# Feed-forward of a decoder layer on one core: the next pair's tiles are turned between the two down products, gamma's operation stops waiting for the power, and the last output tile is stored in two halves

## The chip, the core and the metric

The kernel runs on one core of a Trainium2 chip. The metric is the time of one execution in microseconds of the device. TensorE (PE) multiplies, VectorE (DVE), ScalarE (ACT) and GpSimd (POOL) do the elementwise work, and SyncE (SP) issues the loads and stores. The engines run beside each other and wait for each other through semaphores.

## The reference, cut to what matters

The layer is self attention, cross attention and a feed-forward block, each on a layer-normed input and each added to the residual. There are 8 tiles (batches) of 128 rows by 512 columns. Only the feed-forward block is touched by the change:

```
def _layernorm(x, gamma, beta):
    mu = jnp.mean(x, axis=-1, keepdims=True)
    var = jnp.var(x, axis=-1, keepdims=True)
    return (x - mu) * jax.lax.rsqrt(var + LN_EPS) * gamma + beta
logits = jnp.einsum('bsh,he->bse', hidden_states, gate_w)
routing_weights, selected_experts = jax.lax.top_k(logits, K)
h = jax.nn.relu(jnp.einsum('bsh,hi->bsi', hidden_states, up_w)) ** 2
shared_out = jnp.einsum('bsi,ih->bsh', h, down_w)
x_latent = jnp.einsum('bsh,hl->bsl', hidden_states, fc1_w)
expert_out = jnp.einsum('bsl,lm->bsm', x_latent, expert_w)
moe_out = expert_out * jnp.sum(routing_weights, axis=-1, keepdims=True)
routed_out = jnp.einsum('bsl,lh->bsh', moe_out, fc2_w)
return _layernorm(shared_out + routed_out, ln_gamma, ln_beta)
```

Its input is the layer-normed residual, and the residual is added to its result.

## The kernel before

The order on each engine is written out by hand: each engine has its own program, and each step waits on counting semaphores. Every float32 product is made of three products of a high and a low part (`split3`, lines 223 to 225), so each operand of a matmul exists twice: ACT copies the high part (names that end in h), DVE subtracts it from the source for the low part (names that end in l).

The feed-forward works on pairs of tiles, so there are four pairs; the first three run in a loop (`Fori`), the last one, `last`, stands behind it without what prepares a next pair. For a pair `c`, TensorE does in this order: the gate product (lines 1054 and 1055, from X3h and X3l, the transposed normed input), the product with fc1 (into LTh, LTl), eight up products (into hr, hq, and then HBh, HBl), the product with fc2 for both tiles (F2h, F2l), then `turn_x3(c + 1)`, which transposes the next pair's two normed tiles xn3 into banks 2 and 3 (line 928, four transposes for each tile), and then the two down products of 24 matmuls each, one for each tile t (DNh, DNl with HBh, HBl, into banks 6 and 7).

```
if not last:

    pe.wait_ge(c_v_h, 4 * c + 2)
    turn_x3(c + 1)

pe.wait_ge(b_g_w, ffn_ready(NF - 1))
pe.wait_ge(b_v_x, NB * XKV + 1)
for t in range(2):

    for m in range(IC):
        if t == 0 and m % 2 == 0:
            pe.wait_ge(c_v_h, 4 * c + m // 2 + 1)
```

`turn_x3` waits for each xn3 tile (`c_v_xn`), which DVE writes (line 1652) in the midst of the same pair's hidden layer, with the power -1/2 of the variance from POOL (`inv_std`, line 576). The transposed tiles are copied out as X3h by ACT (`x3_hi`) and X3l by DVE (`x3_lo`). The next pair's gate product waits for both (`c_v_x`).

Behind the down product of a tile, DVE adds the two parts (line 1764, yy), takes its statistics (`norm_stats`, lines 1410 to 1414: mv holds mean and variance, var_eps the variance for the power), subtracts the mean and multiplies by gamma (line 1768; here "gamma's operation"), then multiplies by rstd and adds xb, the residual plus beta, to give yo (line 1773). SP stores yo of a tile (line 477). POOL works out rstd from var_eps (line 576, here "the power").

Of the kernel before, what the change touches and what calls it, by code (L numbers as in the profile page):

```python
# [29 lines left out]
ALU = mybir.AluOpType  # L30
# [4 lines left out]
NB = 8  # L35
D = 512
# [12 lines left out]
KEYS = 2 * P  # L49
# [14 lines left out]
def decoder_layer(nc, x, ctx, s_wq, s_wk, s_wv, s_wo, x_wq, x_wk, x_wv, x_wo, gate_w, up_w, down_w,  # L64
                  fc1_w, fc2_w, expert_w, gamma, beta, rope, out):
    with ExitStack() as stack:
# [24 lines left out]
        rstd = sb("rstd", "C", 1.375, [1])  # L91
# [114 lines left out]
        yy = sb("yy", "WO", 16, [2, D])  # L206
        yo = sb("yo", "WO", 20, [2, D])
        xb = sb("xb", "WO", 24, [2, D])
# [49 lines left out]
        ld_gate, c_ld, c_out = sem("ld_gate"), sem("c_ld"), [sem("c_out0"), sem("c_out1")]  # L258
# [7 lines left out]
        c_g_r, c_g_xb = sem("c_g_r"), sem("c_g_xb")  # L266
# [99 lines left out]
        def _(sp):  # L366
# [102 lines left out]

            sp.sem_inc(c_out[0], 16)  # L470
            sp.sem_inc(c_out[1], 16)
            with sp.Fori(0, NB // 2) as c:
                for t in range(2):

                    tile = sp.snap(2 * c + t)
                    sp.wait_ge(c_v_n, 6 * c + 3 * t + 9)
                    sp.dma_start(out[tile], yo[:, t, :]).then_inc(c_out[t], 16)
            sp.wait_ge(c_out[0], 16 * (NB // 2) + 16)
            sp.wait_ge(c_out[1], 16 * (NB // 2) + 16)


        @block.gpsimd
# [139 lines left out]
        def _(pe):  # L622
# [300 lines left out]
            def turn_x3(c):  # L923

                for t in range(2):
                    pe.wait_ge(c_v_xn, 2 * c + t + 1)
                    for kc in range(KC):
                        op = pe.transpose(bank[2 + t][:, kc * P:(kc + 1) * P], xn3[:, t, kc * P:(kc + 1) * P],
                                          ident[:])
                    op.then_inc(c_pe_x, 1)  # L930
# [117 lines left out]
            def pair(c, last):  # L1048

                pe.wait_ge(c_v_x, 2 * c + 2)  # L1050
                pe.wait_ge(c_v_y, 2 * c + 1)

                for kc in range(KC):
                    pe.matmul(bank[0][:, 0:KEYS], GT[:, kc, :], X3h[:, kc, :], start=kc == 0, stop=False)
                    op = pe.matmul(bank[0][:, 0:KEYS], GT[:, kc, :], X3l[:, kc, :], start=False, stop=kc == KC - 1)
                op.then_inc(c_pe_g, 1)

                pe.wait_ge(c_v_y, 2 * c + 2)
                for m in range(LC):
                    for kc in range(KC):  # L1060
                        op = split3(pe, bank[1][:, m * KEYS:(m + 1) * KEYS], F1h[:, kc, m * P:(m + 1) * P],
                                    F1l[:, kc, m * P:(m + 1) * P], X3h[:, kc, :], X3l[:, kc, :], kc == 0, kc == KC - 1)
                op.then_inc(c_pe_l, 1)


                for n in range(IC // 2):
                    for mm in range(2):
                        m = 2 * n + mm
                        for kc in range(KC):
                            op = split3(pe, bank[2 + n][:, mm * KEYS:(mm + 1) * KEYS], UPh[:, kc, m * P:(m + 1) * P],  # L1070
                                        UPl[:, kc, m * P:(m + 1) * P], X3h[:, kc, :], X3l[:, kc, :],
                                        kc == 0, kc == KC - 1)
                    op.then_inc(c_pe_h, 1)
                    if n == 0:
                        pe.wait_ge(c_a_g, c + 2)
                        for t in range(2):
                            op = pe.transpose(bank[0][:, KEYS + t * P:KEYS + (t + 1) * P],
                                              lgT[:, t * P:(t + 1) * P], ident[:])
                        op.then_inc(c_pe_gt, 1)
                pe.wait_ge(c_v_l, c + 1)  # L1080


                pe.wait_ge(c_v_r, c + 1)
                for t in range(2):

                    for kc in range(LC):
                        op = split3(pe, bank[t][:], LTh[:, kc, t * P:(t + 1) * P], LTl[:, kc, t * P:(t + 1) * P],
                                    F2h[:, kc, :], F2l[:, kc, :], kc == 0, kc == LC - 1)
                    op.then_inc(c_pe_y, 1)
                if not last:  # L1090

                    pe.wait_ge(c_v_h, 4 * c + 2)
                    turn_x3(c + 1)

                pe.wait_ge(b_g_w, ffn_ready(NF - 1))
                pe.wait_ge(b_v_x, NB * XKV + 1)
                for t in range(2):
# [4 lines that stand above are left out]
                        op = split3(pe, bank[6 + t][:], HBh[:, m, t * P:(t + 1) * P], HBl[:, m, t * P:(t + 1) * P],  # L1102
                                    DNh[:, m, :], DNl[:, m, :], m == 0, m == IC - 1)
                    op.then_inc(c_pe_y, 1)

            with pe.Fori(0, NB // 2 - 1) as c:
                pair(c, False)
            pair(NB // 2 - 1, True)


# [264 lines left out]
        def _(dve):  # L1375
# [279 lines left out]
            def x3_lo(c):  # L1655
                for t in range(2):
                    dve.wait_ge(c_a_x, 2 * c + t + 1)
                    lo(X3l[:, :, t * P:(t + 1) * P], bank[2 + t][:].rearrange("p (k n) -> p k n", k=KC),
                       X3h[:, :, t * P:(t + 1) * P]).then_inc(c_v_x, 1)
# [68 lines left out]
            def pair(c, last):  # L1728
                dve.wait_ge(c_a_l, c + 1)
                lo(LTl[:].rearrange("p m n -> p (m n)"), bank[1][:],  # L1730
                   LTh[:].rearrange("p m n -> p (m n)")).then_inc(c_v_l, 1)
                for n in range(IC // 2):
                    dve.wait_ge(c_a_hr, 4 * c + n + 1)

                    dve.scalar_tensor_tensor(out=hq[:, n % 2, :], in0=bank[2 + n][:], scalar=0.0, in1=hr[:, n % 2, :],
                                             op0=ALU.max, op1=ALU.mult).then_inc(c_v_h2, 1)
                    dve.wait_ge(c_a_h, 4 * c + n + 1)
                    lo(HBl[:, 2 * n:2 * n + 2, :].rearrange("p m n -> p (m n)"), hq[:, n % 2, :],
                       HBh[:, 2 * n:2 * n + 2, :].rearrange("p m n -> p (m n)")).then_inc(c_v_h, 1)
                    if n == 1:  # L1740

                        dve.wait_ge(c_pe_gt, c + 1)
                        halves = bank[0][:, KEYS:2 * KEYS].rearrange("p (t s n) -> p t n s", t=2, n=NE)[:, :, :, 0:2]
                        dve.tensor_reduce(logits[:], halves, AX.X, ALU.add)
                        dve.drain()
                        for t in range(2):
                            dve.max(top8[:, t, :], logits[:, t, :])
                        dve.drain()
                        dve.tensor_tensor(route[:], top8[:, :, 0], top8[:, :, 1], ALU.add).then_inc(c_v_r, 1)
                    if not last and n in (0, 2):  # L1750

                        norm_stats(x_res[:, 2 * c + 2 + n // 2, :], c_v_st)
                        ln3(c + 1, n // 2, 4 * c + 3 + n // 2)
                for t in range(2):

                    dve.wait_ge(c_pe_y, 4 * c + 1 + t)
                    dve.tensor_scalar(yr[:, t, :], bank[t][:], route[:, t:t + 1], None, ALU.mult).then_inc(c_v_y, 1)
                if not last:
                    x3_lo(c + 1)
                for t in range(2):  # L1760

                    dve.wait_ge(c_pe_y, 4 * c + 3 + t)
                    dve.wait_ge(c_v_y, 2 * c + 3 + t)
                    dve.tensor_tensor(yy[:, t, :], yr[:, t, :], bank[6 + t][:], ALU.add)
                    norm_stats(yy[:, t, :], c_v_st)
                    dve.wait_ge(c_g_r, 4 * c + t + (3 if last else 5))

                    dve.scalar_tensor_tensor(out=yy[:, t, :], in0=yy[:, t, :], scalar=mv[:, 0:1], in1=gam[:],
                                             op0=ALU.subtract, op1=ALU.mult).then_inc(c_v_n, 1)
                    dve.wait_ge(c_v_n, 6 * c + 3 * t + 7)  # L1770
                    dve.wait_ge(c_g_xb, 2 * c + t + 1)
                    dve.wait_ge(c_out[t], 16 * c + 16)
                    dve.scalar_tensor_tensor(out=yo[:, t, :], in0=yy[:, t, :], scalar=rstd[:], in1=xb[:, t, :],
                                             op0=ALU.mult, op1=ALU.add).then_inc(c_v_n, 2)


            dve.sem_inc(c_v_y, 2)
# [47 lines left out]
```

## Time and profile before

| what | value |
|---|---|
| time, median of 3 runs | 1031.45 us (1030.69 to 1032.15) |
| profiled execution, its own time | 1030.99 us |
| span of the profile | 1029.3 us |
| outside the span | 1.69 us |
| share of TensorE in the chain that ended last | 85% |

The span is what the profiler recorded from the first to the last instruction; what is outside of it does not change with the order inside. All times in the sections below are microseconds from the start of that span.

### The profile page before, as it was taken

Reading aid. Unit: us, or ns where it says so; the run is one execution under the profiler, and the core shown is the slowest. Engines: PE = TensorE matmul, PEld = TensorE weight load, DVE = VectorE, ACT = ScalarE, POOL = GpSimd, SP = SyncE. Lnnn points to the kernel's source line nnn. Section 1 sums busy time; section 2 is a strip of 40 time slices with the busy share of each in tenths; the row PEclk is TensorE's granted clock in tenths of the full one; section 3 lists DMA queues with packets and bytes.
Section 4 is the critical chain, followed back from the end, with each engine's and each line's share of the span. In section 5 each row is a group of like instructions: output and inputs, shape, how many; then the busy total and the mean of one; then the engine's idle time right before and its main releaser. Section 6 shows DMA issues by size and latency. Waiting matters only on the chain.

```text
span 1029.3 us, 15828 instructions
## 1 busy us (share of the span) xinstructions
PE 1014.7 (99%) x5624; PEld 850.2 (83%) x5624; DVE 641.6 (62%) x1303; ACT 523.7 (51%) x1591; POOL 384.0 (37%) x369
## 2 busy tenths in 40 slices
PE   8999999999999999999999999999999999999997
PEld 7777777777888888888888888888888888888986
DVE  6888888887435655556555556555546667555554
ACT  5766666666524645445455446545436557422111
POOL 3645544444233533324433225433217346311110
PEclk9999999999999999999999999999999999999999
DMA  9310011104651221202212103121112223000000
GB/s 341 110 42 22 21 42 42 42 21 144 182 164 54 73 60 43 92 22 69 65 41 73 62 21 92 42 81 33 62 41 83 68 86 101 16 19 20 20 21 21
DMA packets 70105, 68.38 MB, mean 66 GB/s; under 512 B 3984, under 2 KB 53904, under 8 KB 70032
## 3 DMA queue, kind: packets, MB, share of 16 engines
q1 hardware_dynamic: 70032, 67.43, 21.0%
q8 instruction: 43, 0.70, 0.3%
q14 instruction: 30, 0.25, 0.1%
HBM read 48.55 MB, written 18.87 MB: 66 GB/s over the span
## 4 chain that ended last, share of the span: by engine, by line
PE 85%; issue 7%; DVE 4%; DMA 1%; POOL 1%; ACT 1%; SPq 1%; POOLq 0%; DVEq 0%
PE bank L223 24%; PE bank L225 23%; PE bank L224 23%; PE bank L1013 5%; PE bank L753 3%; PE bank L715 1%; PE bank L719 1%; DMA rawO<-in_L_attn_Wo_dram 1%; DVE b_nb L1626 1%; PE bank L722 1%; PE bank L725 1%; POOL rstd L576 1%; DVE Kbdl L1477 0%; DVE b_max L1623 0%; POOL xb L611 0%
## 5 line engine op out<-in xcount | busy, mean ns | idle before, releaser
L570 POOL TENSOR_TENSOR Pb<-Pb,b_rec 128x512 f32<-128x512 f32 x128 | 133.6, 1044 | 349.6 <-DVE b_rec L1630 348.5
L1623 DVE TENSOR_REDUCE b_max<-bank 128x2 f32<-128x512 f32 x128 | 87.8, 686 | 82.4 <-PE bank L225 82.1
L1115 ACT ACTIVATE PTh<-bank 128x512 fp32r<-128x512 f32 x128 | 76.2, 596 | 115.1 <-PE bank L1013 114.3
L1258 ACT ACTIVATE Pb<-bank,b_nb 128x256 f32<-128x256 f32 x256 | 119.2, 475 | 15.4 <-DVE b_nb L1626 15.3
L1172 ACT ACTIVATE Pa<-bank,a_nb 128x128 f32<-128x128 f32 x256 | 90.5, 368 | 45.6 <-DVE a_nb L1502 44.8
L223 PE MATMUL bank<-WOh,Oh 128*128 128x512 f32 x256 | 110.6, 432 | 0.2
L532 POOL TENSOR_TENSOR Pa<-Pa,a_rec 128x512 f32<-128x512 f32 x64 | 68.2, 1066 | 102.0 <-DVE a_rec L1508 101.4
L223 PE MATMUL bank<-XTh,WQh 128*128 128x512 f32 x256 | 101.6, 397 | 0.0
L225 PE MATMUL bank<-WOh,Ol 128*128 128x512 f32 x256 | 100.9, 394 | 0.0
L224 PE MATMUL bank<-WOl,Oh 128*128 128x512 f32 x256 | 100.4, 392 | 0.0
L225 PE MATMUL bank<-XTh,WQl 128*128 128x512 f32 x256 | 99.9, 390 | 0.0
L224 PE MATMUL bank<-XTl,WQh 128*128 128x512 f32 x256 | 99.7, 390 | 0.0
L1378 DVE TENSOR_TENSOR PTl<-bank,PTh 128x512 fp32r<-128x512 f32 x128 | 87.6, 684 | 9.8 <-ACT PTh L1115 9.8
L1378 DVE TENSOR_TENSOR Ql<-bank,Qh 128x512 fp32r<-128x512 f32 x64 | 44.2, 692 | 79.2 <-ACT Qh L1115 79.2
L1115 ACT ACTIVATE Oh<-bank 128x512 fp32r<-128x512 f32 x64 | 38.2, 598 | 82.0 <-PE bank L225 82.0
L1013 PE MATMUL bank<-ident,Pb 128*128 128x128 f32 x512 | 76.7, 272 | 0.0
L225 PE MATMUL bank<-KV,Ql 128*128 128x256 f32 x256 | 72.4, 283 | 0.0
L224 PE MATMUL bank<-KV,Qh 128*128 128x256 f32 x256 | 72.3, 283 | 0.0
L223 PE MATMUL bank<-KV,Qh 128*128 128x256 f32 x256 | 71.8, 281 | 0.0
L1115 ACT ACTIVATE Qh<-bank 128x512 fp32r<-128x512 f32 x64 | 38.1, 597 | 65.5 <-PE bank L225 65.5
L1013 PEld LDWEIGHTS bank<-ident,Pb 128*128 128x128 f32 x512 | 61.3, 140 | 8.4
L1378 DVE TENSOR_TENSOR Ol<-bank,Oh 128x512 fp32r<-128x512 f32 x64 | 44.1, 689 | 38.0 <-ACT Oh L1115 38.0
(231 smaller groups left out, 2682.8 us busy)
## 6 DMA issues: line engine op xcount, KB each, us to landing
kv_scratch<-KVst SPq DMA_DIRECT2D x64, 256.0 KB, 2.9
KV<-kv_scratch SPq DMA_DIRECT2D x32, 512.0 KB, 3.4
raw<-in_L_xattn_Wo_dram SPq DMA_DIRECT2D x32, 256.0 KB, 3.3
raw<-in_L_xattn_Wq_dram SPq DMA_DIRECT2D x24, 256.0 KB, 4.2
cx<-in_ctx_dram SPq DMA_DIRECT2D x8, 256.0 KB, 9.1
raw_first<-in_L_xattn_Wq_dram SPq DMA_DIRECT2D x8, 256.0 KB, 4.4
raw<-in_L_ffn_up_w_dram SPq DMA_DIRECT2D x8, 256.0 KB, 3.8
raw<-in_L_ffn_down_w_dram SPq DMA_DIRECT2D x8, 256.0 KB, 2.7
```

The costliest lines, as they stand in the source:

```text
L223: pe.matmul(dst, lh, rh, start=start, stop=False)
L224: pe.matmul(dst, lh, rl, start=False, stop=False)
L225: return pe.matmul(dst, ll, rh, start=False, stop=stop)
L532: gp.tensor_tensor(pj, pj, a_rec[:, SG * j:SG * j + SG].unsqueeze(2).to_broadcast([P, SG, P]), ALU.mult).then_inc(g_norm, 1)
L570: gp.tensor_tensor(pk, pk, b_rec[:, k % 4, :].unsqueeze(2).to_broadcast([P, 2, KEYS]), ALU.mult).then_inc(b_g_norm, 1)
L753: op = pe.transpose(bank[5 + j % 2][:, c * P:(c + 1) * P], Pa[:, j % PS, c * P:(c + 1) * P], ident[:])
L1013: op = pe.transpose(bank[3 + k % 2][:, c * KEYS + h * P:c * KEYS + (h + 1) * P], Pb[:, k % 4, h, c * P:(c + 1) * P], ident[:])
L1115: return act.activation(dst, src, ACT.Copy)
L1172: op = act.activation(Pa[:, j % PS, c * P:(c + 1) * P], bank[2 + j % 3][:, c * P:(c + 1) * P], ACT.Exp, bias=a_nb[:, h:h + 1], scale=1.0, ...
L1258: op = act.activation(Pb[:, k % 4, h, :], bank[k % 3][:, h * KEYS:(h + 1) * KEYS], ACT.Exp, bias=b_nb[:, k % 4, h:h + 1], scale=X_SCALE, a ...
L1378: return dve.tensor_tensor(dst, src, f32(hi_part), ALU.subtract)
L1623: dve.tensor_reduce(b_max[:, k % 4, :], bank[k % 3][:].rearrange("p (h k) -> p h k", h=2), AX.X, ALU.max).then_inc(b_v_mx, 1)
```

## The change

Four things are changed. On TensorE, `turn_x3(c + 1)` moves from ahead of the down products to between the two of them, and its wait for `c_v_h` goes, since the first down product waits for more of it. On DVE, `x3_lo(c + 1)` moves accordingly: from ahead of both tiles' normalisation to behind gamma's operation of tile 0. Gamma's operation no longer waits for the power (`c_g_r`) but for the load of gamma (`c_ld`); the wait for the power stands ahead of the last operation instead. For the last tile that operation is cut into two halves of 256 columns, and SP stores each by itself; the last pair's stores are taken out of SP's loop for that.

```
-                if not last:
-
-                    pe.wait_ge(c_v_h, 4 * c + 2)
-                    turn_x3(c + 1)
-
                 pe.wait_ge(b_g_w, ffn_ready(NF - 1))
...
                     op.then_inc(c_pe_y, 1)
+                    if t == 0 and not last:
+
+                        turn_x3(c + 1)
...
-                if not last:
-                    x3_lo(c + 1)
                 for t in range(2):
...
                     norm_stats(yy[:, t, :], c_v_st)
-                    dve.wait_ge(c_g_r, 4 * c + t + (3 if last else 5))
-
+                    dve.wait_ge(c_ld, 32)
                     dve.scalar_tensor_tensor(out=yy[:, t, :], in0=yy[:, t, :], scalar=mv[:, 0:1], in1=gam[:],
                                              op0=ALU.subtract, op1=ALU.mult).then_inc(c_v_n, 1)
+                    if t == 0 and not last:
+                        x3_lo(c + 1)
+                    dve.wait_ge(c_g_r, 4 * c + t + (3 if last else 5))
...
-                    dve.scalar_tensor_tensor(out=yo[:, t, :], in0=yy[:, t, :], scalar=rstd[:], in1=xb[:, t, :],
-                                             op0=ALU.mult, op1=ALU.add).then_inc(c_v_n, 2)
+                    for n in range(2 if last and t else 1):
+
+                        cols = slice(n * KEYS, (n + 1) * KEYS) if last and t else slice(0, D)
+                        dve.scalar_tensor_tensor(out=yo[:, t, cols], in0=yy[:, t, cols], scalar=rstd[:],
+                                                 in1=xb[:, t, cols], op0=ALU.mult,
+                                                 op1=ALU.add).then_inc(c_v_n, 1 if last and t else 2)
```

and on SP:

```
+            done = 6 * (NB // 2) + 6
+            sp.wait_ge(c_v_n, done - 3)
+            sp.dma_start(out[NB - 2], yo[:, 0, :]).then_inc(c_out[0], 16)
+            for n in range(2):
+                cols = slice(n * KEYS, (n + 1) * KEYS)
+                sp.wait_ge(c_v_n, done - 1 + n)
+                sp.dma_start(out[NB - 1][:, cols], yo[:, 1, cols]).then_inc(c_out[1], 16)
```

How this stands in the engines' programs (line numbers of the changed kernel are 5 to 12 higher at these places; x4 is four alike in a row; ISA and REGISTER_ALU rows carry the loop's waits and counters).

TensorE at the end of a pair in the loop, before: the last matmuls with fc2, the transposes of both next tiles (L928), the start of the first down product (DNh, DNl with HBh, HBl).

```order
L224 MATMUL bank<-F2l,LTh 128x512
L225 MATMUL bank<-F2h,LTl 128x512
L1092 ISA
L926 ISA
L928 MATMUL bank<-ident,xn_142 128x128 x4
L926 REGISTER_ALU
L928 MATMUL bank<-ident,xn_142 128x128 x4
L1101 REGISTER_ALU
L223 MATMUL bank<-DNh,HBh 128x512
```

TensorE in the changed kernel, at the end of the first and the start of the second down product:

```order
L224 MATMUL bank<-DNl,HBh 128x512
L225 MATMUL bank<-DNh,HBl 128x512
L933 ISA
L935 MATMUL bank<-ident,xn_142 128x128 x4
L933 REGISTER_ALU
L935 MATMUL bank<-ident,xn_142 128x128 x4
L223 MATMUL bank<-DNh,HBh 128x512
```

The eight transposes have moved behind 24 matmuls of the first down product; nothing else on TensorE has moved.

DVE in a pair of the loop, before: from the products with the routing weight (yr) to tile 0's last operation (yo).

```order
L1757 TENSOR_SCALAR yr<-bank,route 128x512 x2
L1378 TENSOR_TENSOR X3l<-bank,X3h 128x4x128
L1657 REGISTER_ALU
L1378 TENSOR_TENSOR X3l<-bank,X3h 128x4x128
L1764 TENSOR_TENSOR yy<-yr,bank 128x512
L1410 BN_STATS stats<-yy 128x6
L1412 BN_AGGR mv<-stats 128x2
L1414 TENSOR_SCALAR var_eps<-mv 128x1
L1766 REGISTER_ALU
L1768 SCALAR_TENSOR_TENSOR yy<-yy,mv,gam 128x512
```

The same place in the changed kernel:

```order
L1762 TENSOR_SCALAR yr<-bank,route 128x512 x2
L1767 TENSOR_TENSOR yy<-yr,bank 128x512
L1415 BN_STATS stats<-yy 128x6
L1417 BN_AGGR mv<-stats 128x2
L1419 TENSOR_SCALAR var_eps<-mv 128x1
L1770 SCALAR_TENSOR_TENSOR yy<-yy,mv,gam 128x512
L1383 TENSOR_TENSOR X3l<-bank,X3h 128x4x128
L1662 REGISTER_ALU
L1383 TENSOR_TENSOR X3l<-bank,X3h 128x4x128
L1774 REGISTER_ALU
```

Both X3l operations now stand behind tile 0's sum, statistics and gamma's operation, and ahead of its yo.

DVE at the very end, in the changed kernel, where the last row was a single yo of 128x512 before:

```order
L1767 TENSOR_TENSOR yy<-yr,bank 128x512
L1415 BN_STATS stats<-yy 128x6
L1417 BN_AGGR mv<-stats 128x2
L1419 TENSOR_SCALAR var_eps<-mv 128x1
L1770 SCALAR_TENSOR_TENSOR yy<-yy,mv,gam 128x512
L1781 SCALAR_TENSOR_TENSOR yo<-yy,rstd,xb 128x256 x2
```

The order of the operations is as it was; what moved is the wait for the power, from gamma's operation to the first yo half.

## Rows read from the trace of the kernel before

**Rows 1.** The page's busy times: busy us, share of the span, instructions.

```profile
PE 1014.7 (99%) x5624; PEld 850.2 (83%) x5624; DVE 641.6 (62%) x1303; ACT 523.7 (51%) x1591; POOL 384.0 (37%) x369
```

**Rows 2.** Stretches: second pair, last pair, what follows; length, busy us, clock, DMA share, GB/s.

```profile
930.71:961.88 31.17, 30.32 (x200) 27.65 (x199) 18.57 (x37) 6.65 (x12) 4.73 (x6) 1.00 0.04 17
993.06:1022.25 29.19, 29.19 (x191) 26.64 (x189) 14.49 (x27) 5.90 (x10) 3.64 (x4) 1.00 0.05 20
1022.25:1029.30 7.05, 0.16 (x1) 0.00 (x0) 3.22 (x6) 0.00 (x0) 0.55 (x1) 0.86 0.19 73
```

**Rows 3.** Waits of TensorE in the feed-forward: us in total, times, longest.

```profile
PE bank L928 <- DVE xn L1652: 2.5, 3, 0.8
```

**Rows 4.** Timeline of TensorE, end of the first pair: start, us, instruction, idle before.

```profile
917.88 0.60 PE L928 MATMUL bank<-ident,xn 128*128 128x128 f32 x4
919.31 0.66 PE L928 MATMUL bank<-ident,xn 128*128 128x128 f32 x4 [0.83 <-DVE xn L1652]
919.72 0.47 PE L223 MATMUL bank<-DNh,HBh 128*128 128x512 f32 x1
...
925.27 0.39 PE L223 MATMUL bank<-DNh,HBh 128*128 128x512 f32 x1
```

**Rows 5.** Timeline of TensorE ahead of the first pair, where the same turn stands.

```profile
894.20 1.03 PE L928 MATMUL bank<-ident,xn 128*128 128x128 f32 x8
894.99 0.48 PE L223 MATMUL bank<-WOh,Oh 128*128 128x512 f32 x1
```

**Rows 6.** Timeline of DVE, end of the first pair.

```profile
920.55 0.69 DVE L1378 TENSOR_TENSOR HBl<-hq,HBh 128x512 fp32r<-128x512 f32 x1 [0.70 <-ACT HBh L1115]
...
925.47 0.69 DVE L1764 TENSOR_TENSOR yy<-yr,bank 128x512 f32<-128x512 f32 x1 [1.72 <-PE bank L225]
...
927.26 0.15 DVE L1414 TENSOR_SCALAR var_eps<-mv 128x1 f32<-128x1 f32 x1
```

**Rows 7.** Timeline of DVE after the turn of rows 5.

```profile
895.64 1.28 DVE L1378 TENSOR_TENSOR X3l<-bank,X3h 128x512 fp32r<-128x512 f32 x2
```

**Rows 8.** Timeline of DVE, the end of the last tile.

```profile
1024.24 0.15 DVE L1414 TENSOR_SCALAR var_eps<-mv 128x1 f32<-128x1 f32 x1
1025.06 0.75 DVE L1768 SCALAR_TENSOR_TENSOR yy<-yy,mv,gam 128x512 f32<-128x512 f32 x1 [0.66 <-POOL rstd L576]
1025.90 0.75 DVE L1773 SCALAR_TENSOR_TENSOR yo<-yy,rstd,xb 128x512 f32<-128x512 f32 x1
```

**Rows 9.** Timeline of POOL there: the last power.

```profile
1024.47 0.55 POOL L576 TENSOR_TENSOR rstd<-var_eps,half 128x1 f32<-128x1 f32 x1 [4.89 <-DVE var_eps L1414]
```

**Rows 10.** Timeline of DVE and POOL in self attention: a power beside other work.

```profile
66.14 0.15 DVE L1414 TENSOR_SCALAR var_eps<-mv 128x1 f32<-128x1 f32 x1
66.21 0.17 DVE L1508 RECIPROCAL a_rec<-a_sum 128x4 f32<-128x4 f32 x1
...
66.37 0.55 POOL L548 TENSOR_TENSOR rstd<-var_eps,half 128x1 f32<-128x1 f32 x1 [0.29 <-DVE var_eps L1414]
```

**Rows 11.** Timeline in self attention: POOL's product started beside a DVE operation.

```profile
49.06 0.52 DVE L1423 TENSOR_SCALAR xn<-x_res,mv,rstd 128x512 f32<-128x512 f32 x1
49.22 1.25 POOL L532 TENSOR_TENSOR Pa<-Pa,a_rec 128x512 f32<-128x512 f32 x1 [0.73 <-DVE a_rec L1508]
```

**Rows 12.** Timeline of POOL there: the same product by itself.

```profile
51.85 1.04 POOL L532 TENSOR_TENSOR Pa<-Pa,a_rec 128x512 f32<-128x512 f32 x1 [1.39 <-DVE a_rec L1508]
```

**Rows 13.** Timeline of DVE in self attention: a product of two SBUF tiles.

```profile
62.00 1.09 DVE L1477 TENSOR_TENSOR Kbdl<-KTl,bd_mask 128x512 fp32r<-128x512 f32 x1
```

**Rows 14.** POOL's line 517 as a whole: min/median/max ns.

```profile
L517 POOL TENSOR_TENSOR Kbdh<-KTh,bd_mask x32: 1034/1040/1490, 24.3 to 244.1; 128x512 fp32r<-128x512 f32 x32
```

**Rows 15.** Timeline of DVE in self attention: two halves of 256 columns.

```profile
58.52 0.76 DVE L1378 TENSOR_TENSOR PTal<-bank,PTah 128x256 fp32r<-128x256 f32 x2 [0.33 <-ACT PTah L1115]
```

**Rows 16.** Timeline of SP: the issue of the last store.

```profile
1026.82 0.33 SPq L477 DMA_DIRECT2D out_dram<-yo  x1
```

**Rows 17.** The stretch in which the last store moves (columns as in rows 2).

```profile
1027.58:1028.60 1.02, 0.00 (x0) 0.00 (x0) 0.00 (x0) 0.00 (x0) 0.00 (x0) 0.50 0.68 257
```

More of the change, by code:

```diff
@@ L471, in _ @@
             sp.sem_inc(c_out[1], 16)
-            with sp.Fori(0, NB // 2) as c:
+            with sp.Fori(0, NB // 2 - 1) as c:
                 for t in range(2):
@@ L477, in _ @@
                     sp.dma_start(out[tile], yo[:, t, :]).then_inc(c_out[t], 16)
+            done = 6 * (NB // 2) + 6
[5 more added lines that the diff above has]
+                sp.dma_start(out[NB - 1][:, cols], yo[:, 1, cols]).then_inc(c_out[1], 16)
             sp.wait_ge(c_out[0], 16 * (NB // 2) + 16)
-            sp.wait_ge(c_out[1], 16 * (NB // 2) + 16)
+            sp.wait_ge(c_out[1], 16 * (NB // 2) + 32)
         @block.gpsimd
```

## The prediction

> **What bounds the kernel now.** I read the busy times first. TensorE is busy for 1014.7 of 1029.3 us [rows 1], so a change can only gain where TensorE waits, where it does work that isn't needed, or behind its last matmul. Then I cut the feed-forward at the first gate matmul of each pair [rows 2]. A pair of the loop takes 31.17 us with TensorE busy for 30.32 (the pairs ahead of and behind the one shown take 31.25 and 31.18, alike); the last pair, which turns no tiles for a next one, takes 29.19 without a gap. The granted clock is 1.00 in all of them. Behind the last matmul come 7.05 us in which DVE, POOL, SP and the store work one after the other. So there are two places to look at: what the turn costs in three pairs, and this tail.
>
> The view of waits names the first: three waits of the transposes (line 928) for xn3, 2.5 us together [rows 3]. The timeline shows one: four transposes start at 917.88, then TensorE is idle for 0.83, the other four start at 919.31, and the first down product at 919.72 [rows 4]. The same eight transposes in one go, ahead of the first pair, take 894.99 - 894.20 = 0.79 [rows 5]. In the tail, gamma's operation starts at 1025.06, 0.66 after DVE had nothing else to wait for than the power [rows 8], which ran from 1024.47 to 1025.02 [rows 9].
>
> **The turn.** Before, from the end of the fc2 product to the first down matmul: 919.72 - 917.88 = 1.84 [rows 4]. After, the down product starts at 917.88 and the turn comes 24 matmuls later. These take 925.27 - 919.72 = 5.55 [rows 4], of which 0.11 is the slower start behind transposes: a matmul in a row takes 10.88 / 48 = 0.227 (48 down matmuls from 919.72 + 0.11 to the gate), so 5.44 without it. The turn stands at 917.88 + 5.44 = 923.32. The second xn3, which TensorE waited for until 919.31, is 4.0 us old then, so the transposes run in one go, 0.79. The slower start of the next matmul is paid before and after. Saved: 1.84 - 0.79 = 1.05 for each of three pairs, **3.15 us**. Bounds: below, only the idle time of the rows vanishes, 3 x 0.83 = 2.5. Above, all that a pair with a turn costs more than the last one, less the turn itself: 3 x (31.17 - 29.19 - 0.79) = 3.6. I take 3.15, as both its rows show the very instructions that move.
>
> Two waits come closer for it. The first down product needs the fourth HBl at its 19th matmul. That was hidden by the turn; now it is asked for at 917.88 + 18 x 0.227 = 921.96. HBl is there at 920.55 + 0.69 = 921.24 [rows 6], and its chain (hr, hq, HBh) isn't touched. Cover left: 0.7 us.
>
> The other is X3l, which the next gate product waits for. It stands on DVE behind tile 0's sum, statistics and gamma's operation now, so behind the first down product. DVE starts the sum 0.20 after that product (925.47 against 925.27, rows 4 and 6), at 923.52. The variance starts 927.26 - 925.47 = 1.79 later [rows 6], at 925.31; gamma's operation without a wait 0.07 behind it, as the next instruction in self attention does (66.21 against 66.14) [rows 10], at 925.38 for 0.75. X3l takes 1.28 for both tiles [rows 7]: 926.1 to 927.4. In rows 7 X3l started 1.44 after the turn, here it would 2.8 after it, so ACT's X3h is no limit. The next gate product comes at 923.32 + 0.79 + 0.11 + 5.44 = 929.66. **Cover left: 2.2 us.** Queued behind X3l on DVE are tile 0's yo and all of tile 1; nobody but SP's store waits for the first, and the second needs the second down product, which ends at 929.66 as well. POOL's orders don't change. The wait for gamma's load ends before the first pair's sums, as it did.
>
> **The tail, gamma's operation.** It starts 0.07 behind the variance, at 1024.31, and ends at 1025.06. Before, yo followed 1025.90 - 1025.06 = 0.84 after gamma's start [rows 8]; so it could start at 1025.15, and the power is done at 1025.02: 0.75 us earlier than before. But the power starts at 1024.47 [rows 9], 0.16 behind gamma's operation, which reads two tiles of SBUF (yy and gam). Has the trace shown that such a pair gets in each other's way? A power beside DVE operations with one SBUF input or a PSUM input keeps its 0.55 [rows 10]. But a product of two SBUF tiles on DVE took 1.09 beside POOL's line 517 [rows 13], where HBl, also from two SBUF tiles, takes 0.69 alone [rows 6]. The other way round, line 517 on POOL has a median of 1040 ns and up to 1490 [rows 14], and POOL's product by a reciprocal, started while DVE was in a normalisation, took 1.25 [rows 11], by itself 1.04 [rows 12]. There DVE ended at 49.58 and POOL at 50.47, 0.89 later: of POOL's 1.04, 0.15 went on beside DVE and the rest waited. I carry that over: the power ends 0.55 - 0.15 = 0.40 after gamma's end, at 1025.46, yo starts 0.04 later as gamma did before (1025.06 against 1025.02), at 1025.50. Saved: 1025.90 - 1025.50 = **0.40 us**. Bounds: 0.75 if the two don't meet; 0 if the power comes first and holds gamma's operation. I take 0.40, since DVE's is the earlier start.
>
> The Trainium skill, SBUF — State Buffer, section "Who interferes with whom", says that a DVE instruction with two SBUF inputs contends with a GpSimd instruction that reads SBUF, and that the second of the two to issue fully blocks until the first is done. By that rule the power would not begin before 1025.06, yo would start at 1025.65, and this term would be 0.25 instead of 0.40; the trace agrees as to who waits, and its 0.15 us is the difference.
>
> **The tail, the halves.** Two operations of 256 columns take 0.76 together [rows 15] where one of 512 takes 0.69 [rows 6]; with the yo's 0.75 the second half ends some 0.08 later than the whole did. Its store moves half as much: the whole one kept the 16 engines busy for 0.68 x 1.02 = 0.69 [rows 17], so 0.35 less. The first half's store needs SP for 0.33 [rows 16] and is issued some 0.35 ahead of the second, so it is out of the way. Saved: 0.35 - 0.08 = **0.27 us**. Bounds: -0.08, if a store's time doesn't fall with its size, to 0.35. I take 0.27. Rewriting SP's loop costs nothing: SP waits for yo for microseconds between any two stores.
>
> **Sum.** 3.15 + 0.40 + 0.27 = 3.82 us. Against the profiled execution's own time, 1030.99 - 3.82 = 1027.17. That execution lies 0.46 below the median of the runs shown, 1031.45; from the median the sum gives **1027.6 us**, which is my forecast.
>
> **The rivals.**
> - *The power isn't held.* Then the tail gives 0.75 and 0.27: 1027.3. For it: powers of 0.55 in all rows. Against: none of them ran beside a DVE operation with two SBUF inputs.
> - *The tail gives back what it gains.* The power goes first and gamma's operation waits, or the second store ends no sooner: 3.15 - 0.08 = 3.07, 1028.4. The start order of rows 8 and 9 speaks against it.
> - *HBl takes the place of xn3.* If the fourth HBl comes 1 us later than in rows 6, each pair loses 0.3: 1028.5. Against: nothing in its chain moves, and the cover of 0.7 is the same in the second pair.
> - *The idle time only moves.* The change doesn't do what it is made for: TensorE waits elsewhere as long, at HBl or the gate, and only the tail gains: 1030.8.
> - *Slower: X3l decides.* The place is DVE's queue between the two down products. From 2.2 us later than worked out above the gate waits, and from 2.2 + 1.05 + 0.2 = 3.5 us later (the tail's gain spread over three pairs) the kernel is slower than before. At 4.5 us, if DVE came to X3l only behind tile 1, it would be 3 x 1 us slower: 1034.5. Against: the durations ahead of X3l are those of rows 6 to 8, and tile 1 stands behind it in DVE's program.
>
> **How the numbers follow.** A measurement of this kernel can tell about 0.2%, 2.1 us, from no change. Chances: the forecast 0.52, the power not held 0.15, the tail given back 0.14, HBl 0.07, idle time moved 0.08, X3l 0.04. The first three are faster by more, HBl nearly always (0.06): 0.87 faster. The idle time moved and the rest of HBl are the same: 0.09; X3l slower: 0.04. The bounds of the terms add up to 2.5 + 0 - 0.08 = 2.4 and 3.6 + 0.75 + 0.35 = 4.7, so 1026.8 to 1029.1; the runs before lie 0.8 to either side of their median, half of which I add below and a little above: 1026.5 to 1029.3. That leaves out only the last two rivals and the ends.
>
> **What the changed profile would show.** Right: no wait of the transposes on TensorE, eight in one row, 0.79 to the next matmul; a loop pair of 30.1; no wait of TensorE for HBl or X3l; X3l some 2 us ahead of the gate; the last power about 1.0 long or late, yo 0.4 nearer to the variance; two stores of 128 KB, the last ending some 0.27 sooner after yo's start. Wrong: a wait on TensorE at the 19th down matmul or at the gate (line 1061), transposes that still take 1.8, or a power of 0.55 beside gamma's operation.

## The result, and the profile after

The changed kernel takes 1027.58 us, the median of 6 runs (1026.12 to 1028.65), and the kernel before, run beside it, 1031.35 us, the median of 6 runs (1029.81 to 1032.15). The ratio is 0.9965, with an interval of 0.9954 to 0.9976. That is 3.77 us faster, where 3.82 were forecast. That the two come so close is partly chance, since the interval alone is some 1.1 us wide to either side; the rows below tell the terms apart. The profiled execution took 1026.12 us, with a span of 1024.4.

The stretches of the changed kernel, cut as in [rows 2] at the first gate matmul of the first, the second and the last pair and at the end of the last matmul (length, busy us, clock, DMA share, GB/s):

```profile
898.40:928.60 30.20, 30.20 (x199) 27.77 (x199) 15.76 (x32) 6.76 (x12) 4.62 (x5) 1.00 0.07 26
928.60:958.70 30.10, 30.10 (x200) 27.66 (x198) 18.30 (x37) 6.77 (x12) 5.61 (x6) 1.00 0.05 18
988.80:1017.99 29.19, 29.19 (x191) 26.64 (x189) 14.30 (x27) 5.90 (x10) 4.51 (x4) 1.00 0.05 17
1017.99:1024.40 6.41, 0.16 (x1) 0.00 (x0) 3.25 (x7) 0.00 (x0) 0.99 (x1) 0.80 0.15 52
```

The reader is to see three things. TensorE is now busy for all of a pair with a turn, 30.20 and 30.10 us (the third takes 30.10 too) against 31.25, 31.17 and 31.18: 1.05, 1.07 and 1.08 us less. The last pair, which has no turn to move, is as long as before, 29.19. And the stretch behind the last matmul fell from 7.05 to 6.41. Together 3.20 + 0.64 = 3.84 us (the ends of the spans are read to 0.1 us). The span shrank by 4.9; the other 1.06 us lie ahead of the feed-forward (its first gate stands at 898.40 against 930.71 - 31.25 = 899.46), where nothing was changed; the last section tells where they come from.

TensorE of the changed kernel at the end of the first pair (start, us, instruction; the first of these rows is the 19th down matmul):

```profile
920.90 0.39 PE L223 MATMUL bank<-DNh,HBh 128*128 128x512 f32 x1
922.27 1.03 PE L935 MATMUL bank<-ident,xn 128*128 128x128 f32 x8
923.06 0.48 PE L223 MATMUL bank<-DNh,HBh 128*128 128x512 f32 x1
928.60 0.28 PE L1061 MATMUL bank<-X3h,GT 128*128 128x256 f32 x1
```

No row has a wait. All eight transposes stand in one, and the next matmul starts 0.79 after the first of them, the same as in [rows 5]; in [rows 4] it was 1.84.

DVE of the changed kernel there, the queue that the two covers hang on:

```profile
919.51 0.69 DVE L1383 TENSOR_TENSOR HBl<-hq,HBh 128x512 fp32r<-128x512 f32 x1 [0.70 <-ACT HBh L1120]
922.47 0.69 DVE L1767 TENSOR_TENSOR yy<-yr,bank 128x512 f32<-128x512 f32 x1 [0.94 <-PE bank L225]
924.25 0.15 DVE L1419 TENSOR_SCALAR var_eps<-mv 128x1 f32<-128x1 f32 x1
924.33 0.74 DVE L1770 SCALAR_TENSOR_TENSOR yy<-yy,mv,gam 128x512 f32<-128x512 f32 x1
924.99 1.28 DVE L1383 TENSOR_TENSOR X3l<-bank,X3h 128x512 fp32r<-128x512 f32 x2
926.18 0.74 DVE L1781 SCALAR_TENSOR_TENSOR yo<-yy,rstd,xb 128x512 f32<-128x512 f32 x1
```

HBl is done at 919.51 + 0.69 = 920.20 and asked for at 920.90: a cover of 0.70. X3l is done at 926.27 and the gate asks for it at 928.60: a cover of 2.33.

DVE and then POOL of the changed kernel behind the last matmul:

```profile
1019.98 0.15 DVE L1419 TENSOR_SCALAR var_eps<-mv 128x1 f32<-128x1 f32 x1
1020.05 0.74 DVE L1770 SCALAR_TENSOR_TENSOR yy<-yy,mv,gam 128x512 f32<-128x512 f32 x1
1021.24 0.88 DVE L1781 SCALAR_TENSOR_TENSOR yo<-yy,rstd,xb 128x256 f32<-128x256 f32 x2 [0.44 <-POOL rstd L583]
```

```profile
1020.22 0.99 POOL L583 TENSOR_TENSOR rstd<-var_eps,half 128x1 f32<-128x1 f32 x1 [4.46 <-DVE var_eps L1419]
```

Gamma's operation no longer waits (0.66 in [rows 8]); instead the power takes 0.99 where it took 0.55 in [rows 9], and yo waits 0.44 for it. From the variance's start to yo's start it is 1.26, before 1025.90 - 1024.24 = 1.66 [rows 8].

### The profile page after: what moved, and what is told of

It is laid out like the page before. It is cut to its first block, busy times and chain, and to the rows that moved or that the text cites. A ratio compares the mean times of both kernels' runs of the same rounds, so it can differ in the third digit from the quotient of the medians.

```text
span 1024.4 us, 15822 instructions
## 1 busy us (share of the span) xinstructions
PE 1014.0 (99%) x5624; PEld 851.1 (83%) x5624; DVE 641.5 (63%) x1304; ACT 524.3 (51%) x1591; POOL 387.2 (38%) x369
## 4 chain that ended last, share of the span: by engine, by line
PE 94%; DVE 4%; issue 1%; ACT 1%; POOL 0%; POOLq 0%; DVEq 0%
PE bank L223 27%; PE bank L225 26%; PE bank L224 26%; PE bank L1020 5%; PE bank L760 3%; PE bank L722 1%; PE bank L726 1%; DVE b_nb L1631 1%; PE bank L732 1%; PE bank L729 1%; PE bank L850 1%; DVE Kbdl L1482 0%; DVE b_max L1628 0%; DVE PTl L1383 0%; PE bank L675 0%
```

## The experiments

**The turn alone.** The kernel before with the turn and X3l moved; gamma's operation waits and the last tile goes out whole.

```
-  if not last: turn_x3(c + 1)        # ahead of both down products
   ... down product t ...
+      if t == 0 and not last: turn_x3(c + 1)
-  if not last: x3_lo(c + 1)          # ahead of tile 0's sum
   ... tile t: sum, statistics, wait for the power, gamma ...
+      if t == 0 and not last: x3_lo(c + 1)
```

> The kernel before with the turn between the down products and X3l behind gamma's operation of tile 0, nothing of the tail changed. My theory (three pairs lose their wait, 1.05 us each): pairs of the loop 30.2 us from gate to gate as in the changed kernel, tail from the last sum's start to the end 6.85 us as before, time 3.15 us under the kernel before (ratio 0.9969). X3l comes 0.7 us later than in the changed kernel, as gamma's operation waits for the power again, 1.6 us ahead of the gate, so nothing waits. Rival (the time came from the tail or from the stages ahead of the feed-forward): pairs 31.2 us or no gain.

Measured: 1028.0 us, ratio 0.9967 [0.9955, 0.9979]. TensorE has no idle time in a pair; they take 30.20, 30.10 and 30.10 (the second):

```profile
929.72:959.82 30.10, 30.10 (x200) 27.66 (x199) 18.48 (x37) 6.77 (x12) 4.72 (x6) 1.00 0.05 17
```

X3l, which stands behind a gamma operation that waits for the power here, is done at 928.12, still 1.6 us ahead of the gate. So the turn gives its 3.2 us by itself.

**The rest without the turn.** The changed kernel with turn_x3 and x3_lo put back (the diff above, read the other way round).

> The changed kernel with the turn and X3l put back to their places, so gamma's operation without the wait and the two halves alone. My theory: pairs 31.2 us as before, power 0.99 us beside gamma's operation, tail from the last sum's start to the end 6.2 us instead of 6.85, time 0.65 us under the kernel before, which a measurement can't tell from no change (ratio 0.9994). Rival (the tail gives much of the gain): a ratio of 0.998 or less.

Measured: 1030.38 us, ratio 0.9992 [0.9983, 1.0001]. The pairs are back at 31.28, 31.18 and 31.16, with waits of 0.85, 0.85 and 0.84 for xn3. What follows the last matmul keeps its gain (from the last sum's start at 1023.69 to the end 6.2 us, as expected), and the power is held as in the changed kernel:

```profile
1025.72 0.99 POOL L583 TENSOR_TENSOR rstd<-var_eps,half 128x1 f32<-128x1 f32 x1 [4.46 <-DVE var_eps L1421]
```

The gain behind the last matmul, 0.64 us in the rows, is too small for the times to tell. By the rows the two parts add up without touching each other.

**Is it the place of the turn, or the wait?** The kernel before, with the turn where it was; only the second tile's statistics and normalisation come one step earlier in DVE's program, so that xn3 is ready.

```
-  if not last and n in (0, 2):
-      norm_stats(x_res[:, 2 * c + 2 + n // 2, :], c_v_st); ln3(c + 1, n // 2, 4 * c + 3 + n // 2)
+  if not last and n in (0, 1):
+      norm_stats(x_res[:, 2 * c + 2 + n, :], c_v_st);      ln3(c + 1, n, 4 * c + 3 + n)
```

> The kernel before with its turn in its old place, but the second tile's statistics and normalisation one step of the hidden layer earlier (behind the second of the four, not the third), so that xn3 is there when TensorE asks. If the gain is the vanished wait: no wait of the transposes, eight in one row of 0.79 us, pairs 30.2 us, time 3.15 us under the kernel before (ratio 0.9969), the same as with the turn moved. If the place between the two down products is what gives: pairs stay at 31.2 us. A third way: the hidden layer's own chain comes late by the 2 us of statistics, the first down product waits for HBl, and part of the gain is lost.

Measured: 1027.8 us, ratio 0.9967 [0.9955, 0.9979], pairs of 30.20, 30.10 and 30.10. TensorE there:

```profile
917.44 1.04 PE L928 MATMUL bank<-ident,xn 128*128 128x128 f32 x8
918.23 0.47 PE L223 MATMUL bank<-DNh,HBh 128*128 128x512 f32 x1
```

Eight transposes in one go, 0.79, ahead of both products: the gain is the vanished wait and the turn that no longer breaks in two, not where the turn stands. TensorE waits for nothing else in the feed-forward, so the third way did not occur.

**What holds the power.** The changed kernel, but the sum of a tile is written back to its PSUM bank, and statistics and gamma's operation read it there. Gamma's operation then has one input in SBUF instead of two.

```
-  dve.tensor_tensor(yy[:, t, :], yr[:, t, :], bank[6 + t][:], ALU.add)
+  dve.tensor_tensor(bank[6 + t][:], yr[:, t, :], bank[6 + t][:], ALU.add)
-  ... in0=yy[:, t, :], scalar=mv[:, 0:1], in1=gam[:] ...
+  ... in0=bank[6 + t][:], scalar=mv[:, 0:1], in1=gam[:] ...
```

> The changed kernel with the sum of both parts written back into its PSUM bank, so that gamma's operation reads one tile of SBUF (gamma) and one of PSUM; the computation is the same. If two SBUF inputs on DVE are what holds the power: power 0.55 us in all rows, the last tile's yo 0.84 us behind gamma's start instead of 1.19, so 0.35 us nearer, tail 5.85 us instead of 6.2; the time 0.3 us under the changed kernel (ratio to the kernel before 0.996). If it is any operation of DVE of that length: power stays at 0.99 us and nothing changes. If writing to and reading from PSUM costs DVE more, the sum, statistics or gamma's operation grow by up to 0.1 us each and eat the gain.

Measured: 1027.2 us, ratio 0.9959 [0.9946, 0.9973]. DVE, then POOL, behind the last matmul:

```profile
1021.99 0.15 DVE L1419 TENSOR_SCALAR var_eps<-mv 128x1 f32<-128x1 f32 x1
1022.05 0.74 DVE L1770 SCALAR_TENSOR_TENSOR yy<-bank,mv,gam 128x512 f32<-128x512 f32 x1
1022.89 0.88 DVE L1781 SCALAR_TENSOR_TENSOR yo<-yy,rstd,xb 128x256 f32<-128x256 f32 x2
```

```profile
1022.22 0.55 POOL L583 TENSOR_TENSOR rstd<-var_eps,half 128x1 f32<-128x1 f32 x1 [4.89 <-DVE var_eps L1419]
```

The power is back at 0.55, though it starts 0.17 behind gamma's operation as before, and yo follows 0.84 after gamma's start instead of 1.19. From the sum's start to gamma's it takes 1.87 where it takes 1.86 in the changed kernel, so the third outcome, a slower DVE, did not occur. So it is the second SBUF input of gamma's operation that holds POOL, and it costs 0.35 us. By the rows this is the best version; the times alone can't tell it from the changed kernel, as the intervals overlap.

**The last tile whole.** The changed kernel with one yo operation and one store for the last tile. SP's last two stores stay written out behind the loop.

```
-  for n in range(2): wait for half n; sp.dma_start(out[NB - 1][:, cols], yo[:, 1, cols])
+  sp.wait_ge(c_v_n, done); sp.dma_start(out[NB - 1], yo[:, 1, :])
```

> The changed kernel with the last tile's last operation and store whole. My theory: the last yo starts as in the changed kernel, 3.05 us behind the start of the last sum, takes 0.75 us, and from its start to the end it takes 3.38 us as before, where the halves take some 3.15: the halves give 0.2 to 0.27 us. Rival: from yo's start to the end 3.15 us or less, so the halves give nothing or cost.

Measured, in one run: 1027.84 us beside 1031.1 for the kernel before; the span ends at 1026.1. DVE, then SP:

```profile
1022.86 0.75 DVE L1779 SCALAR_TENSOR_TENSOR yo<-yy,rstd,xb 128x512 f32<-128x512 f32 x1 [0.50 <-POOL rstd L581]
```

```profile
1023.64 0.34 SPq L482 DMA_DIRECT2D out_dram<-yo  x1
```

From yo's start to the end it is 3.24 us, neither the 3.38 expected nor the rival's 3.15: before 1029.30 - 1025.90 = 3.40 [rows 2, 8], in the changed kernel 1024.40 - 1021.24 = 3.16. So taking the halves away lost only about 0.1 (spans are read to 0.1 us), and 0.16 of what had been put down to them stayed. Its place is the start of the store. Before, it was issued at 1026.82 [rows 16], 0.17 after yo's end at 1026.65; here at 1023.64, 0.03 after yo's end at 1023.61. In both other kernels whose loop issues this store, the turn alone and the statistics brought forward, it is 0.18. SP's instructions at its stores in the changed kernel (duration ns min/median/max, first and last start) tell why:

```profile
L477 SPq FUSED_REGOPS  x6: 46/46/52, 927.0 to 993.2; - x6
L477 SPq MOVE out_dram<-yo x6: 29/29/29, 927.0 to 993.2; - x6
L477 SPq DMA_DIRECT2D out_dram<-yo x6: 332/333/357, 927.1 to 993.3; - x6
L484 SPq DMA_DIRECT2D out_dram<-yo x2: 342/382/423, 1021.7 to 1022.1; - x2
L480 SPq DMA_DIRECT2D out_dram<-yo x1: 342/342/342, 1016.6 to 1016.6; - x1
```

In the loop the wait, whose value is worked out from the loop's counter, is an instruction of its own (FUSED_REGOPS, 0.05 us), and a register move for the tile's number (0.03) follows before the issue. The stores written out behind the loop have neither. What each of the two costs of the 0.14 was not tested apart.

**X3l one step later.** The changed kernel with x3_lo behind tile 0's yo instead of ahead of it.

```
-  if t == 0 and not last: x3_lo(c + 1)      # behind gamma's operation
   ... waits, yo ...
+  if t == 0 and not last: x3_lo(c + 1)
```

> The changed kernel with both X3l operations behind tile 0's last operation instead of ahead of it. My theory (2.3 us of cover at the gate): X3l ends some 0.9 us later, with 1.4 us to spare, pairs stay at 30.2 us, nothing waits. Rival (X3l is near its limit): TensorE waits at the gate and pairs grow.

Measured, in one run: 1027.48 us, no wait on TensorE. DVE, and the gate on TensorE:

```profile
927.22 0.75 DVE L1779 SCALAR_TENSOR_TENSOR yo<-yy,rstd,xb 128x512 f32<-128x512 f32 x1 [0.81 <-POOL rstd L583]
927.89 1.28 DVE L1383 TENSOR_TENSOR X3l<-bank,X3h 128x512 fp32r<-128x512 f32 x2
```

```profile
929.95 0.28 PE L1061 MATMUL bank<-X3h,GT 128*128 128x256 f32 x1
```

X3l is done at 929.17, 0.8 us ahead of the gate, where 1.4 were expected. The cover shrank by more than yo's 0.75, because yo itself now waits 0.81 for the held power. The time is the same: cover costs nothing until it is gone.

**X3l behind tile 1's sum.** The slower rival, made to happen, in two runs of the same kernel.

```
   ... tile t: sum ...
+  if t == 1 and not last: x3_lo(c + 1)
   ... statistics, gamma ...
-  if t == 0 and not last: x3_lo(c + 1)
```

> The changed kernel with both X3l operations behind tile 1's sum, so behind the second down product. My theory (the gate is the next to wait, and only from there on): X3l ends 0.28 + 0.69 + 0.07 + 1.28 = 2.3 us behind the last down matmul, the gate waits that long in each of three pairs, pairs 32.5 us, time 6.9 us above the changed kernel, so 3 us above the kernel before. Rival (X3l is not what the gate waits for, or there is other cover): pairs below 31.5 us.

> The kernel with X3l behind tile 1's sum once more, unchanged, since one look gave 1037.2 us, 2.5 us more than its three waits of 2.3 us explain: the granted clock was 0.5 for some 3 us behind two of the three waits. If that belongs to such waits, the time is 1036 to 1038 us in all rounds (ratio to the kernel before 1.005 to 1.007) and a stretch at 0.5 stands behind some waits of this profile too. If it was that one execution's, the ratio is 1.003 and the clock 1.00.

Measured: 1037.22 us in the first run; in the second 1037.9 us, the median of four executions (1036.61 to 1039.14), ratio 1.0066 [1.0049, 1.0083]. Of the first: TensorE's wait, then the second, third and last pair (columns as in [rows 2]):

```profile
PE bank L1061 <- DVE X3l L1383: 6.4, 3, 2.1
```

```profile
931.95:964.46 32.51, 30.36 (x198) 27.58 (x199) 18.38 (x38) 6.77 (x12) 5.61 (x6) 1.00 0.04 16
964.46:998.29 33.83, 31.76 (x199) 28.98 (x199) 18.34 (x37) 6.77 (x12) 5.61 (x6) 0.95 0.04 16
998.29:1029.10 30.81, 30.81 (x190) 28.25 (x190) 13.60 (x26) 5.90 (x10) 4.51 (x4) 0.94 0.04 16
```

With a wait of 2.1 us a pair takes 32.51 instead of 30.10, so 2.4 more. But the third pair has lost 1.3 us more and the last 1.6, with no wait to show for it; their granted clock is 0.95 and 0.94. Where it fell, in the second run (first the microsecond in which the first wait ends, at 931.28, then three that follow the second wait, which ends at 963.79; from 932 to 936 the clock is 1.00 as well):

```profile
931.00:932.00 1.00, 0.72 (x6) 0.72 (x7) 0.84 (x2) 0.00 (x0) 0.00 (x0) 1.00 0.00 0
965.00:966.00 1.00, 1.00 (x6) 1.00 (x6) 0.58 (x1) 0.38 (x1) 0.99 (x1) 0.50 0.00 0
966.00:967.00 1.00, 1.00 (x7) 1.00 (x6) 0.72 (x1) 0.00 (x0) 0.00 (x0) 0.50 0.00 0
967.00:968.00 1.00, 1.00 (x7) 1.00 (x6) 0.03 (x1) 0.00 (x0) 0.77 (x1) 0.60 0.00 0
```

So a wait of TensorE here costs its length, 0.3 us more (the next experiment tells where they come from) and, behind the second and the third of them, some 3 us at half the clock. That is why the expectation, 6.9 us above the changed kernel or 1034.5, was missed by some 3 us.

**HBl late.** The changed kernel with the two yr products (`yr<-bank,route`, 1.40 us for both) moved on DVE ahead of the fourth hq, in the pairs with a turn, so that HBl comes later by them.

```
+  if n == 3 and not last: both yr products    # in the loop over the hidden blocks, ahead of hq
   ...
-  both yr products
+  if last: both yr products
```

> The changed kernel with the two products with the routing weight (1.32 us of DVE) put ahead of the fourth hq in the three loop pairs, so that the fourth HBl ends 1.3 us later. My theory (0.70 us of cover at the 19th matmul of the first down product): TensorE waits there for 0.6 to 0.7 us in each of three pairs, pairs 30.7 to 30.8 us, time 1.9 us above the changed kernel. Rival (HBl is not near its limit): no wait and pairs of 30.1 us. The gate keeps its cover in both.

Measured, in one run: 1030.21 us; pairs of 31.03, 30.93 and 30.93, so 0.83 more each. The wait, and its first place on TensorE:

```profile
PE bank L223 <- DVE HBl L1383: 1.6, 3, 0.5
```

```profile
922.28 0.39 PE L225 MATMUL bank<-DNh,HBl 128*128 128x512 f32 x1
923.18 0.50 PE L223 MATMUL bank<-DNh,HBh 128*128 128x512 f32 x1 [0.51 <-DVE HBl L1383]
923.51 0.39 PE L224 MATMUL bank<-DNl,HBh 128*128 128x512 f32 x1
```

The cover of 0.70 was real: as soon as HBl is pushed beyond it, TensorE waits for it, and by the pairs the kernel loses two thirds of the gain, 2.5 of 3.8 us. The expectation of 0.6 to 0.7 for each pair was low. In a row the matmuls start 0.23 apart; here the 19th starts 0.90 behind the 18th, 0.67 late, though the row counts only 0.51 as idle, from the 18th's end on. The next follows 0.33 behind it instead of 0.23. So a wait costs some 0.3 us more than the idle time shown.

## Why the prediction was right, and where it wasn't

**The turn, 1.05 us for each pair.** Right: 1.05, 1.07 and 1.08 by the stretches, 3.20 against 3.15. The working held too: eight transposes in one go, 0.79. The statistics brought forward gave the same with the turn in its old place, so what is gained is xn3's wait and the second start of a broken turn.

**The cover for HBl, 0.7 us, and for X3l, 2.2 us.** Right: 0.70 and 2.33. Both were tested by using them up: HBl pushed back by 1.3 us made TensorE wait, X3l pushed back by one operation did not and by a tile did.

**Gamma's operation, 0.40 us.** Right, in its place and in its mechanism. The power ends at 1021.21, 0.42 after gamma's end at 1020.79 (0.40 forecast), and yo comes 1.66 - 1.26 = 0.40 sooner. The rival that the power isn't held falls: 0.99, not 0.55. With the sum left in PSUM the power is back at 0.55, which shows the second SBUF input as the cause. The Trainium skill, SBUF — State Buffer, section "Who interferes with whom", says that a DVE instruction with two SBUF inputs contends with a GpSimd instruction that reads SBUF, and that the one that issues later is fully blocked. The trace agrees with who is held and by what; but by a full block the power would have ended 0.55 after gamma's end, and it ended 0.42 after.

The way to the size was weaker than its result, though. The 0.15 us that went on beside DVE was read from [rows 11], where DVE's operation has one SBUF tile as input (x_res), not two. So one SBUF input does not always leave POOL alone, and [rows 10] don't show that it does: the RECIPROCAL there ends at 66.38, as the power starts (66.37). What that power ran beside reads a PSUM bank. The trace of the kernel before has that operation, and a pair that does fit the argument, DVE's product of two SBUF tiles with POOL's line 517 started behind it (DVE, then POOL):

```profile
66.29 0.66 DVE L1502 TENSOR_REDUCE a_nb<-bank 128x4 f32<-128x512 f32 x1
```

```profile
59.91 0.73 DVE L1477 TENSOR_TENSOR Kbdl<-KTl,bd_mask 128x512 fp32r<-128x512 f32 x1
```

```profile
60.05 1.49 POOL L517 TENSOR_TENSOR Kbdh<-KTh,bd_mask 128x512 fp32r<-128x512 f32 x1
```

There DVE ends at 60.64 and POOL at 61.54, 0.90 later; of the 1.04 that line 517 takes as a rule [rows 14], 0.14 went on beside DVE. With gamma's operation it is 0.55 - 0.42 = 0.13. So the size holds, from a row that the prediction did not use. Which operations with one SBUF input hold POOL, and which don't, was not tested.

**The halves, 0.27 us.** The size came out near, 0.24 (the tail's 0.64 less 0.40), but for another reason, and here a step failed: "Rewriting SP's loop costs nothing: SP waits for yo for microseconds between any two stores." The wait does hide what SP does ahead of it, but in the loop the wait is an instruction of its own and the register move stands behind it. Written out behind the loop, the store is issued 0.03 after yo instead of 0.17: a gain of 0.14, which the sum had at nothing. The halves themselves were costed too high. The two operations take 0.88 where one takes 0.75, so the last half ends 0.13 later (0.08 forecast). From the issue to the end of the span it is 1024.40 - 1022.14 = 2.26 with half a tile against 1026.1 - 1023.64 = 2.46 with a whole one: 0.20 shorter (0.35 forecast). Net 0.07, or 0.08 by the way from yo's start to the end (3.24 and 3.16). The two errors nearly cancelled, so that the term came out near its forecast by luck.

**The rivals.** That idle time only moves is refuted: no wait of TensorE is left in the feed-forward. The tail gave nothing back, and HBl came no later: its cover is the 0.70 forecast. The slower rival did not occur, but the run that made it happen shows it mispriced: 1037.9 us, not 1034.5. Its waits were 2.1 us, about what was worked out (4.5 - 2.2 = 2.3); what was missing is mainly the granted clock behind them, 1.3 + 1.6 us.

## What to carry to other kernels

Where one engine is busy for 99% of the span, look for the few waits that return in each loop pass, and before moving work past them work out when each operand of the work that moves up will be asked for; the operand nearest to its limit can be tested by making it late. A wait that is hidden until some point costs more than its length beyond it: here 0.3 us each, and 1.3 and 1.6 us where the clock fell behind it. In a tail where each instruction waits for the last, look at which operands lie in SBUF and at what an engine does between the event that it waits for and its next instruction: 0.35 and 0.14 us here.

## What the runs showed of the hardware that was not expected

The granted clock fell to 0.50, which is the 1.2 GHz level, behind waits of 2.1 us on TensorE, though not behind the first of the three; this came back in the second run. What tells the first from the others stays open. Of the four executions of the second run, two took 1036.61 and 1036.87 us at a mean clock of 0.996 and 0.995, and two 1039.14 and 1038.94 at 0.994; a third such stretch in these would fit, but no trace of them is kept.

Between the profiled executions, differences of up to 2.2 us arise at the start. The first residual addition in self attention, of the kernel before, the changed one, and the changed one without the turn:

```profile
64.33 0.69 DVE L1566 TENSOR_TENSOR x_res<-x_res,bank 128x512 f32<-128x512 f32 x1 [0.36 <-PE bank L225]
```

```profile
63.27 0.69 DVE L1571 TENSOR_TENSOR x_res<-x_res,bank 128x512 f32<-128x512 f32 x1 [0.36 <-PE bank L225]
```

```profile
65.49 0.69 DVE L1573 TENSOR_TENSOR x_res<-x_res,bank 128x512 f32<-128x512 f32 x1 [0.38 <-PE bank L225]
```

Nothing ahead of it was edited, yet it starts anywhere within 2.2 us; from there to the first gate of the feed-forward it is 835.1 to 835.2 us in these three. So 64.33 - 63.27 = 1.06 of the 4.9 us between the two profiled spans is no gain of the change.
